# First stage of a language-model tower: where GpSimd waits for its embedding gathers

## The chip, the core and the metric

The kernel runs on one core of a Trainium2 chip. The metric is device microseconds of one execution. TensorE multiplies matrices (its weight loads overlap its matmuls), VectorE and ScalarE work on tiles, GpSimd issues the indirect DMAs that gather table rows, SyncE issues the plain DMAs. All DMAs of the core share 16 DMA engines.

## The reference, cut to what matters

```python
def _vgcn(word_emb, gv_ids, adj, W, b):
    ev = word_emb[gv_ids]
    H = jnp.einsum('bgh,bhd->bgd', adj, ev)
    g = H.mean(axis=1)
    return jax.nn.relu(g @ W.T + b)
...
emb = word_emb[input_ids] + pos_emb[:seq_len][None, :, :]
...
graph = jnp.concatenate([g1, g2, g3], axis=1)
...
x = jnp.concatenate([emb, graph], axis=2)
y = x @ W_proj.T + b_proj
...
h = _L0_tok_ref(...)
h = h + _L0_attn_ref(_layernorm(h, axis=-1), ...)
h = h + _L0_ffn_ref(_layernorm(h, axis=-1), ...)
```

There are 64 sequences of 128 tokens, the table has 30522 rows of 192 fp32, and three graphs each have a 128x128 adjacency and 128 node ids for every sequence. The first stage makes the token embeddings with their graph features, projects them and normalizes the rows. A long convolution over the sequence, a router and a feed-forward layer of 8 experts (two chosen for each token) follow.

## The kernel before, in words

The five engines each run a program of their own and meet by semaphores; the order on each engine is the order in which its code is written. The first stage takes the 64 sequences in 16 steps (`NQ`) of 4 (`Q`). Tiles that a step fills have two buffers, `p = i % 2`.

**GpSimd**, `gathers(i)`, lines 466 to 481: a step has 16 gathers of 128 rows each (96 KB): 4 of token embeddings into `emb_g` (line 472, semaphore `emb_in[p]`), then 4 of node embeddings into `ev_g` for each of the three graphs j = 0, 1, 2 (line 480, semaphores `ev_in[p][j]`). Before each group of four it waits until the four gathers that were issued two groups earlier have landed: 

```python
                    landed = emb_in[p] if j < 2 else ev_in[p][0]
                    if j > 0:
                        pool.wait_ge(landed, 16 * Q * (i // 2 + 1))
```

and at line 469, ahead of the next step's first group, for graph 1 of the step before. So behind each wait four gathers are still on their way. `after(pool, emb_t, i - 1)` and `after(pool, gvec, i - 1)` keep it from writing over a buffer that TensorE still reads (two steps back).

**TensorE**, `pair`, lines 599 to 607, in each step: `turn_embeddings` (8 transposes of `emb_g`, lines 567 and 568, when `emb_in[p]` is full), `column_means` of the next step's adjacencies (12 matmuls of 4 columns, line 560), `graph_vectors` (24 matmuls of one column, lines 578 and 579; 8 for each graph, behind a wait for that graph's `ev_in[p][j]`; the last one signals `gvec`), `graph_features` (6 matmuls, line 586), `project` (8 matmuls of 192 columns, lines 595 and 596). In fp32 each of these is run as more than one pass, so the trace counts more than the code. ScalarE copies between them, and VectorE normalizes the projected rows.

**The weights of the experts** are prepared beside this: once in two steps, behind the graph features of the odd step, ScalarE rounds one expert's weights to bf16 (`split_hi`, lines 797 and 798), VectorE makes the remainder (`split_lo`, lines 1012 and 1013), ScalarE's queue stores 1443 KB (line 324). When that store has landed, SyncE (lines 372 to 379) loads the next expert (line 363, 1344 KB) and then two steps' adjacencies (line 359, six DMAs of 256 KB).

After the 16 steps the convolution starts: it needs all rows, so it is behind the last projection and its normalization.

Of the kernel before, what the change touches and what calls it, by code (L numbers as in the profile page):

```python
# [8 lines left out]
GRAPHS, GD = 3, 16  # L9
# [4 lines left out]
Q = 4  # L14
# [36 lines left out]
def tower(nc, t, out):  # L51
    fp32, bf16, i32, u32 = mybir.dt.float32, mybir.dt.bfloat16, mybir.dt.int32, mybir.dt.uint32
    ALU, ACT, AX = mybir.AluOpType, mybir.ActivationFunctionType, mybir.AxisListType
    ctx = ExitStack()
    with ctx:  # L55
        def sb(name, shape, dt=fp32):
            return ctx.enter_context(nc.sbuf_tensor(name, shape, dt))

        def sem(name):
            return ctx.enter_context(nc.semaphore(name))  # L60
# [14 lines left out]
        def after(eng, semaphore, value):  # L75

            if not isinstance(value, int) or value > 0:
                eng.wait_ge(semaphore, value)

        def steps(eng, n, body, first=1, last=0):  # L80

            for it in range(first):
                body(it)
            with eng.Fori(first, n - last) as it:
                body(it)
            for it in range(n - last, n):
                body(it)
# [49 lines left out]
        adj_s = sb("adj_s", [128, 2, GRAPHS, Q, 128])  # L137
# [120 lines left out]
        adj_in = [sem(f"adj_in{p}") for p in range(2)]  # L258
        emb_in = [sem(f"emb_in{p}") for p in range(2)]
        ev_in = [[sem(f"ev_in{p}{j}") for j in range(GRAPHS)] for p in range(2)]  # L260
# [202 lines left out]

        @block.gpsimd
        def _(pool):
            def gathers(i):
                p = i % 2
                if i > 0:
                    pool.wait_ge(ev_in[1 - p][1], 16 * Q * ((i - 1) // 2 + 1))
                after(pool, emb_t, i - 1)  # L470
                for b in range(Q):
                    pool.indirect_dma_start(emb_g[:, p, b, :], None, t["word_emb"],
                                            bass.IndirectOffsetOnAxis(ap=ids_i[:, 0, i * Q + b:i * Q + b + 1], axis=0)).then_inc(emb_in[p], 16)
                after(pool, gvec, i - 1)
                for j in range(GRAPHS):
                    landed = emb_in[p] if j < 2 else ev_in[p][0]
                    if j > 0:
                        pool.wait_ge(landed, 16 * Q * (i // 2 + 1))
                    for b in range(Q):
                        pool.indirect_dma_start(ev_g[:, p, j, b, :], None, t["word_emb"],  # L480
                                                bass.IndirectOffsetOnAxis(ap=ids_i[:, 1 + j, i * Q + b:i * Q + b + 1], axis=0)).then_inc(ev_in[p][j], 16)

            pool.wait_ge(ids_in, 16)
            for i in range(NQ):
                gathers(i)


            def low(i, p):
                pool.wait_ge(ln_done, i + 1)
                after(pool, xn_t, i - 1)  # L490
                pool.sem_inc(pool_turn, 1)
                nc.gpsimd.tensor_copy(xn1[:, p, :].rearrange("p (b d) -> p b d", b=Q), xn[:, p, :, D0:D]).then_inc(xn1_ready, 1)  # L492
                pool.wait_ge(hi_done, i + 1)
                b = bass.ds(i * Q, Q)
                nc.gpsimd.tensor_tensor(xrow[:, b, D:D + D1], xn[:, p, :, D0:D], xrow[:, b, D0:D], ALU.subtract)
                nc.gpsimd.tensor_tensor(xrow[:, b, D + D1:2 * D], xn[:, p, :, 0:D0], xrow[:, b, 0:D0], ALU.subtract).then_inc(lo_done, 1)

            def lows(it):
                for p in range(2):
                    low(2 * it + p, p)  # L500

            steps(pool, NQ // 2, lows)

            def fetch(q):
                after(pool, hid, q - RX + 1)
                for h in range(2):
                    pool.indirect_dma_start(xg_f[:, q % RX, h, :], None, xtab_d,  # L507
                                            bass.IndirectOffsetOnAxis(ap=id_g[:, 2 * q + h:2 * q + h + 1], axis=0)).then_inc(xg_in[q % RX], 16)

            def add_rows(q):  # L510

                for h in range(2):
                    after(pool, scat[h], 16 * q)
                pool.wait_ge(yo_ready, q + 1)
                for h in range(2):
                    pool.indirect_dma_start(out, bass.IndirectOffsetOnAxis(ap=id_s[:, 2 * q + h:2 * q + h + 1], axis=0), yo[:, q % RX, h, :], None,  # L516
                                            compute_op=ALU.add).then_inc(scat[h], 16)


            pool.wait_ge(xrow_out, 16 * NG)  # L520
            pool.wait_ge(w_out, 16 * E)
            pool.wait_ge(ids_done, 1)
            for q in range(AHEAD):
                fetch(q)
            pool.wait_ge(h_out, 16 * (NG + 1))
            for q in range(NT):
                if q + AHEAD < NT:
                    fetch(q + AHEAD)
                if q >= 2:
                    add_rows(q - 2)  # L530
            for q in range(NT - 2, NT):
                add_rows(q)
# [365 lines left out]
        def _(dve):  # L898
# [110 lines left out]
            def split_lo(e):  # L1009
                dve.wait_ge(w_hi, e + 1)  # L1010
                hi_up, lo_up, _, hi_down, lo_down, _ = parts(blob)
                v.tensor_tensor(lo_up, wst[:, 0:WI], hi_up, ALU.subtract)
                v.tensor_tensor(lo_down, wst[:, WI:WE], hi_down, ALU.subtract).then_inc(w_lo, 1)
# [276 lines left out]
```

## Time and profile before

| | |
|---|---|
| median of 3 runs | 1081.44 us (1079.61 to 1084.97) |
| profiled execution | 1084.23 us, span 1082.1 us |
| mean granted TensorE clock | 0.809 |
| busy: TensorE matmuls | 934.4 us (86%) |
| busy: VectorE | 617.5 us (57%) |
| busy: ScalarE | 516.7 us (48%) |
| busy: GpSimd | 668.0 us (62%) |

The spans in the rows below are counted from the first instruction of the profiled execution. A timeline row has its start, its length, the engine (PE is TensorE, DVE is VectorE, ACT is ScalarE, POOL is GpSimd, SPq and ACTq are queues that issue DMAs), the line, the operation, and in brackets the idle time of the engine before it and what ended it; "issue" means that nothing in the profile was waited for. A gather's row on GpSimd is the work of issuing it; its transfer goes on after it. "To landing" is counted from the start of the issuing instruction to the semaphore that tells that all has arrived. Matmul ends are modelled, so two rows that overlap by a few tenths of a microsecond run one behind the other.

### The profile page before, as it was taken

How to read it: one execution, taken by the hardware profiler on the slowest of the kernel's cores; microseconds unless marked ns; L12 is line 12 of the kernel's file. 1: busy time of each engine (PE TensorE's matmuls, PEld its weight loads, DVE VectorE, ACT ScalarE, POOL GpSimd, SP SyncE). 2: the span in 40 equal slices, each digit the busy share in tenths (PEclk: the TensorE clock that was granted, in tenths of full speed). 3: DMA queues.
4: the chain of work that ended last, by engine and by line, in shares of the span. 5: the costliest groups of instructions: out<-in, count | busy, mean ns of one | idle time of the engine just before them, and what ended most of it. 6: DMA issues, size and time to landing. Idle time of an engine off the chain costs nothing. (4 is left out here: it accounts for less than half of the span.)

```text
span 1082.1 us, 22903 instructions
## 1 busy us (share of the span) xinstructions
PE 934.4 (86%) x7666; PEld 893.2 (83%) x7666; DVE 617.5 (57%) x2089; ACT 516.7 (48%) x1211; POOL 668.0 (62%) x592
## 2 busy tenths in 40 slices
PE   2999999999999849488467999999899999999991
PEld 0999999999999849488446999889889989999991
DVE  3056745665557553787684566556555556566661
ACT  2022232213222425478275666666566666666660
POOL 6767777677676000145005788778678878878864
PEclk9967655665566669755558999999999999999996
DMA  6427547357275349304933534754664463334442
GB/s 219 138 67 240 178 143 243 117 193 241 68 240 175 86 128 286 95 1 117 278 127 82 135 59 63 190 136 62 162 166 63 61 161 62 61 58 63 60 50 30
DMA packets 99384, 138.08 MB, mean 128 GB/s; under 512 B 13283, under 2 KB 81030, under 8 KB 97254
## 3 DMA queue, kind: packets, MB, share of 16 engines
q0 software_dynamic: 39552, 53.26, 25.4%
q1 hardware_dynamic: 58742, 73.39, 22.0%
q10 hardware_dynamic: 1008, 10.34, 2.6%
q8 instruction: 50, 0.82, 0.3%
q14 instruction: 32, 0.26, 0.1%
HBM read 98.13 MB, written 38.82 MB: 127 GB/s over the span
## 5 line engine op out<-in xcount | busy, mean ns | idle before, releaser
L889 ACT ACTIVATE Hs<-bank,U 128x256 bf16<-128x256 f32 x426 | 213.6, 501 | 175.6 <-PE bank L721 175.6
L516 POOL DMA_INDIRECT out<-Hs,id_s x142 | 237.4, 1672 | 76.1 <-issue 72.0
L1210 DVE TENSOR_TENSOR Hs<-Hs 128x512 bf16<-128x512 f32 x213 | 147.5, 693 | 171.8 <-ACT Hs L890 168.2
L480 POOL DMA_INDIRECT ev_g<-in_word_emb,ids_i x192 | 189.8, 988 | 73.1 <-issue 53.4
L890 ACT ACTIVATE Hs<-bank,U 128x256 f32<-128x256 f32 x426 | 216.0, 507 | 0.0
L736 PE MATMUL bank<-U,Hs 128*128 128x192 bf16 x852 | 210.0, 247 | 0.3 <-issue 0.3
L738 PE MATMUL bank<-U,Hs 128*128 128x192 bf16 x852 | 208.8, 245 | 0.0
L737 PE MATMUL bank<-U,Hs 128*128 128x192 bf16 x852 | 208.5, 245 | 0.0
L507 POOL DMA_INDIRECT blob<-xtab_d,id_g x142 | 143.8, 1013 | 102.4 <-DVEq L1194 51.4
L717 PE MATMUL bank<-blob,U 128*128 128x256 bf16 x426 | 116.6, 274 | 14.5 <-issue 12.5
L718 PE MATMUL bank<-blob,U 128*128 128x256 bf16 x426 | 116.7, 274 | 0.0
L719 PE MATMUL bank<-blob,U 128*128 128x256 bf16 x426 | 116.7, 274 | 0.0
L720 PE MATMUL bank<-blob,U 128*128 128x256 bf16 x426 | 116.6, 274 | 0.0
L721 PE MATMUL bank<-blob,U 128*128 128x256 bf16 x426 | 116.6, 274 | 0.0
L579 PE MATMUL bank<-cs,ev_g 128*128 128x1 f32 x384 | 99.2, 328 | 0.0
L578 PE MATMUL bank<-cs,ev_g 128*128 128x1 f32 x384 | 98.1, 325 | 0.0
L579 PEld LDWEIGHTS bank<-cs,ev_g 128*128 128x128 f32 x384 | 93.7, 299 | 0.0
L578 PEld LDWEIGHTS bank<-cs,ev_g 128*128 128x128 f32 x384 | 92.2, 295 | 0.0
L492 POOL COPY adj_s<-ev_g 128x256 f32<-128x256 f32 x16 | 6.4, 400 | 125.6 <-ACT ev_g L836 124.9
L737 PEld LDWEIGHTS bank<-U,Hs 128*128 128x128 bf16 x852 | 83.6, 98 | 0.0
L736 PEld LDWEIGHTS bank<-U,Hs 128*128 128x128 bf16 x852 | 82.8, 97 | 0.5 <-issue 0.5
L738 PEld LDWEIGHTS bank<-U,Hs 128*128 128x128 bf16 x852 | 82.6, 97 | 0.0
(183 smaller groups left out, 1769.4 us busy)
## 6 DMA issues: line engine op xcount, KB each, us to landing
adj_s<-in_adj SPq DMA_DIRECT2D x48, 256.0 KB, 7.7
ev_g<-kpad_d SPq DMA_DIRECT2D x24, 512.0 KB, 5.8
U<-blob_d SPq DMA_DIRECT2D x14, 771.0 KB, 4.9
wst<-in_wsrc SPq DMA_DIRECT2D x8, 1344.0 KB
blob_d<-blob ACTq DMA_DIRECT2D x7, 1443.0 KB, 5.6
U<-blob_d SPq DMA_DIRECT2D x14, 672.0 KB, 4.4
xtab_d<-U SPq DMA_DIRECT2D x4, 1552.0 KB, 9.0
out<-Hs SPq DMA_DIRECT2D x4, 1536.0 KB, 11.6
```

Source lines behind the costliest of these rows:

```text
L480: pool.indirect_dma_start(ev_g[:, p, j, b, :], None, t["word_emb"], bass.IndirectOffsetOnAxis(ap=ids_i[:, 1 + j, i * Q + b:i * Q + b + 1], ...
L507: pool.indirect_dma_start(xg_f[:, q % RX, h, :], None, xtab_d, bass.IndirectOffsetOnAxis(ap=id_g[:, 2 * q + h:2 * q + h + 1], axis=0)).the ...
L516: pool.indirect_dma_start(out, bass.IndirectOffsetOnAxis(ap=id_s[:, 2 * q + h:2 * q + h + 1], axis=0), yo[:, q % RX, h, :], None, compute_ ...
L578: mm(bank[3][:, k:k + 1], ev_g[:, p, j, b, 0:D0], cs[:, p, k:k + 1], start=True, stop=True)
L579: last = mm(bank[3][:, 16 + k:17 + k], ev_g[:, p, j, b, D - 128:D], cs[:, p, k:k + 1], start=True, stop=True)
L718: mm(ps, hi[:, a], x2, start=False, stop=False)
L736: mm(ps, hh[w][:, f, n], hi[:, c], start=f == 0, stop=False)
L737: mm(ps, hh[w][:, f, n], lo[:, c], start=False, stop=False)
L738: last = mm(ps, hl[w][:, f, n], hi[:, c], start=False, stop=f == FC - 1)
L889: f(hh[w][:, d, :], ps, ACT.Gelu, bias=bi[:, d:d + 1])
L890: last = f(hf[w][:, d, :], ps, ACT.Gelu, bias=bi[:, d:d + 1])
L1210: last = v.tensor_tensor(hl[w][:, c:c + 2, :], hf[w][:, c:c + 2, :], hh[w][:, c:c + 2, :], ALU.subtract)
```

## The change

In `gathers` all three kinds of waits for landed gathers go, and others take their place. After the four token gathers and the four of graph 0, GpSimd waits until these eight have landed; after the eight of graphs 1 and 2 it waits until those have landed. The waits for `emb_t` and `gvec` stay. The diff also defines a helper, `row_sums`, that nothing calls; it is left out here.

```diff
             def gathers(i):
                 p = i % 2
-                if i > 0:
-                    pool.wait_ge(ev_in[1 - p][1], 16 * Q * ((i - 1) // 2 + 1))
                 after(pool, emb_t, i - 1)
                 for b in range(Q):
                     pool.indirect_dma_start(emb_g[:, p, b, :], None, t["word_emb"],
                                             bass.IndirectOffsetOnAxis(ap=ids_i[:, 0, i * Q + b:i * Q + b + 1], axis=0)).then_inc(emb_in[p], 16)
                 after(pool, gvec, i - 1)
                 for j in range(GRAPHS):
-                    landed = emb_in[p] if j < 2 else ev_in[p][0]
-                    if j > 0:
-                        pool.wait_ge(landed, 16 * Q * (i // 2 + 1))
                     for b in range(Q):
                         pool.indirect_dma_start(ev_g[:, p, j, b, :], None, t["word_emb"],
                                                 bass.IndirectOffsetOnAxis(ap=ids_i[:, 1 + j, i * Q + b:i * Q + b + 1], axis=0)).then_inc(ev_in[p][j], 16)
+                    if j == 0:
+                        pool.wait_ge(emb_in[p], 16 * Q * (i // 2 + 1))
+                        pool.wait_ge(ev_in[p][0], 16 * Q * (i // 2 + 1))
+                for j in (1, 2):
+                    pool.wait_ge(ev_in[p][j], 16 * Q * (i // 2 + 1))
```

No instruction but waits moves. GpSimd's order in the third step (i = 2) of the kernel before, with the semaphores that each instruction waits for (the digits are p and j):

```order
L472 DMA emb_g<-in_word_emb,ids_i 128x192 [waits emb_t,ev_in11]
L472 DMA emb_g<-in_word_emb,ids_i 128x192 x3
L480 DMA ev_g<-in_word_emb,ids_i 128x192 [waits gvec]
L480 DMA ev_g<-in_word_emb,ids_i 128x192 x3
L480 DMA ev_g<-in_word_emb,ids_i 128x192 [waits emb_in0]
L480 DMA ev_g<-in_word_emb,ids_i 128x192 x3
L480 DMA ev_g<-in_word_emb,ids_i 128x192 [waits ev_in00]
L480 DMA ev_g<-in_word_emb,ids_i 128x192 x3
```

The same step of the changed kernel, where lines 472 and 480 have become 480 and 485:

```order
L480 DMA emb_g<-in_word_emb,ids_i 128x192 [waits emb_t,ev_in12,ev_in11]
L480 DMA emb_g<-in_word_emb,ids_i 128x192 x3
L485 DMA ev_g<-in_word_emb,ids_i 128x192 [waits gvec]
L485 DMA ev_g<-in_word_emb,ids_i 128x192 x3
L485 DMA ev_g<-in_word_emb,ids_i 128x192 [waits ev_in00,emb_in0]
L485 DMA ev_g<-in_word_emb,ids_i 128x192 x7
```

The first gather of a step now waits for both later graphs of the step before, and the ninth for the eight ahead of it; the thirteenth waits for nothing.

## Rows read from the trace of the kernel before

**Rows 1.** Waits of TensorE from 27 to 377 us: total us, times, longest.

```profile
PE bank L595 <- ACT xt L783: 13.6, 16, 0.9
PE bank L586 <- ACT gt_s L781: 5.5, 16, 0.3
PE bank L560 <- DVE kT L953: 3.0, 1, 3.0
```

**Rows 2.** Waits of GpSimd from 0 to 377 us.

```profile
POOL ev_g L480 <- issue: 53.4, 175, 0.4
...
POOL ev_g L480 <- PE bank L579: 12.1, 7, 3.1
POOL ev_g L480 <- DMA emb_g<-in_word_emb,ids_i: 4.5, 4, 2.5
...
POOL ev_g L480 <- DMA ev_g<-in_word_emb,ids_i: 1.9, 2, 1.5
```

**Rows 3.** Timeline of TensorE: single matmuls at the steps' edges.

```profile
31.87 0.45 PE L567 MATMUL bank<-ident,emb_g 128*128 128x128 f32 x1
...
58.09 0.42 PE L567 MATMUL bank<-ident,emb_g 128*128 128x128 f32 x1
...
71.46 0.57 PE L579 MATMUL bank<-cs,ev_g 128*128 128x1 f32 x2
...
364.73 0.56 PE L578 MATMUL bank<-cs,ev_g 128*128 128x1 f32 x2
...
367.71 0.57 PE L579 MATMUL bank<-cs,ev_g 128*128 128x1 f32 x2
...
376.41 0.49 PE L596 MATMUL bank<-wp,xt 112*128 112x192 f32 x2
```

**Rows 4.** Line 480 from 0 to 377 us: duration ns and landing us, min/median/max.

```profile
L480 POOL DMA_INDIRECT ev_g<-in_word_emb,ids_i x192: 940/946/2436, 8.3 to 345.9; - x192
...
DMA to landing us min/median/max: 2.6/2.6/3.0
```

**Rows 5.** Timeline of GpSimd: the first gather, and the first wait for graph 0.

```profile
3.12 1.13 POOL L472 DMA_INDIRECT emb_g<-in_word_emb,ids_i  x1 [2.69 <-DMA ids_i<-in_ids]
...
19.59 0.94 POOL L480 DMA_INDIRECT ev_g<-in_word_emb,ids_i  x1 [1.45 <-DMA ev_g<-in_word_emb,ids_i]
```

**Rows 6.** Timeline of GpSimd: token gathers of step 4, the wait for them, the last gather.

```profile
88.80 1.01 POOL L472 DMA_INDIRECT emb_g<-in_word_emb,ids_i  x1 [0.30 <-issue]
...
92.84 0.95 POOL L472 DMA_INDIRECT emb_g<-in_word_emb,ids_i  x1 [0.30 <-issue]
...
101.26 0.94 POOL L480 DMA_INDIRECT ev_g<-in_word_emb,ids_i  x1 [2.47 <-DMA emb_g<-in_word_emb,ids_i]
...
345.86 0.98 POOL L480 DMA_INDIRECT ev_g<-in_word_emb,ids_i  x1 [0.31 <-issue]
```

**Rows 7.** Token gathers issued from 88 to 93 us (step 4): to landing.

```profile
DMA to landing us min/median/max: 7.2/8.0/8.2
```

**Rows 8.** All gathers of line 480 from 0 to 377 us, by line: busy us, mean ns.

```profile
L480 POOL DMA_INDIRECT ev_g<-in_word_emb,ids_i x192 | 189.8, 988 | 73.1 <-issue 53.4 <-PE bank L579 12.1 <-DMA emb_g<-in_word_emb,ids_i 4.5
```

**Rows 9.** Timeline of SyncE's DMA queue: expert loads (first and last of seven), adjacencies.

```profile
87.33 0.33 SPq L363 DMA_DIRECT2D wst<-in_wsrc  x1
...
89.34 3.74 SPq L359 DMA_DIRECT2D adj_s<-in_adj  x6
...
345.75 0.33 SPq L363 DMA_DIRECT2D wst<-in_wsrc  x1
```

**Rows 10.** DMA from 87.3 to 100.6 us: queue, packets, MB, share of 16 engines.

```profile
q1 hardware_dynamic: 1267, 3.00, 69.8%
q0 software_dynamic: 484, 0.98, 21.9%
```

**Rows 11.** Busy us by engine in two stretches, then granted TensorE clock, DMA share, GB/s.

```profile
79.00:85.60 6.60, 6.60 (x59) 6.58 (x57) 5.98 (x19) 2.69 (x6) 5.38 (x5) 1.00 0.62 224
87.00:95.00 8.00, 7.63 (x36) 7.46 (x35) 6.71 (x31) 0.25 (x2) 6.17 (x7) 0.50 0.83 248
```

More of the change, by code:

```diff
@@ L465, in _, with row_sums @@
         def _(pool):
+            def row_sums(n, part):
+                a = adj_s[:, n % 2, :, :, :]
+                if part == 0:
+                    pool.wait_ge(adj_in[n % 2], 16 * GRAPHS * (n // 2 + 1))
+                    nc.gpsimd.tensor_tensor(a[:, :, 0:2, :], a[:, :, 0:2, :], a[:, :, 2:4, :], ALU.add).then_inc(half_sums, 1)
+                else:
+                    pool.wait_ge(half_sums, n + 1)
+                    nc.gpsimd.tensor_tensor(a[:, :, 0, :], a[:, :, 0, :], a[:, :, 1, :], ALU.add).then_inc(summed, 1)
             def gathers(i):
                 p = i % 2
-                if i > 0:
-                    pool.wait_ge(ev_in[1 - p][1], 16 * Q * ((i - 1) // 2 + 1))
                 after(pool, emb_t, i - 1)
```

## The prediction

> **What bounds the first stage now.** I read the waits of TensorE first, since its matmuls fill most of the stage. From its first adjacency work to its last projection it waits for ScalarE's small copies and once for VectorE, 22.1 us in all, and not once for a gather [rows 1]. So TensorE sets the stage's end, which is the end of the last projection: 376.41 + 0.49 = 376.9 us [rows 3]. What follows (normalization, then the convolution, which needs all rows) hangs on that point, so I count a microsecond there as a microsecond of the kernel.
>
> Then GpSimd, which the change touches. A gather is 0.946 us of issuing [rows 4] and 53.4 / 175 = 0.305 us to the next [rows 2], a pitch of 1.25 us; 16 of them are 20.0 us a step. Its waits for landed gathers are rare: 4.5 + 1.9 us in the whole stage. It even waits 12.1 us for TensorE to free buffers [rows 2]. The reason is in the landing times: a gather lands 2.6 us after its issue began [rows 4], and the old wait asks for gathers that lie four issues, 5 us, back. Its lead at the end: the last gather is issued at 345.86 [rows 6], lands 2.6 later at 348.5, and is first needed by the 17th graph-vector matmul at 364.73 [rows 3]. **Lead: 16.2 us.** A change on GpSimd costs nothing until it has used that up.
>
> **The change, part by part.**
>
> *Waits removed.* They end at once nearly always, so at most 6.4 us could come back [rows 2], and the new waits ask for more than they did. Gain: 0.
>
> *Waits added.* The new waits stand directly behind the eighth gather, so its whole flight lies open. From the last issue of a batch to the next one: 2.6 us to landing, plus the reaction. For the reaction: the gather issued at 92.84 landed at most 8.2 us later, at 101.0 [rows 7], and the gather that waited for it started at 101.26 [rows 6]; I take 0.25. A batch of eight takes 7 x 1.25 + 2.6 + 0.25 = 11.6 us instead of 10.0, a step 23.2 instead of 20.0. Behind the waiting GpSimd stand only more gathers; who waits for those is TensorE.
>
> Of a gather's flight the Trainium skill ("DMA: Bandwidth & Descriptors", Anatomy of one DMA on the gpsimd path) says about 2.0 us fixed plus bytes over 436 GB/s; an estimate by it for 96 KB is 2.2 us. The trace has 2.6, which decides; with 2.2 the 31 drains would cost 12 us less than below, inside my range.
>
> *Step 0.* It begins at 3.12 amid the initial loads. Its graph-0 gathers let go of a wait at 19.59 [rows 5]. Before, four more gathers had been issued meanwhile; now the ninth gather starts there. Second batch: 19.59 + 11.6 = 31.2, where step 1 begins.
>
> *Steps 1 to 15.* 15 x 23.2 = 348, so without anything else GpSimd would be through at 379.2.
>
> *Slow issues.* Some issues take up to 2.44 us [rows 4]. Over line 480 the mean is 988 ns against a median of 946 [rows 4, 8]: 192 x 0.042 = 8 us. Before, the lead hid them. Bounds 0 (all fall into a drain) and 8; I take 6: 385.2.
>
> *The load bursts.* Seven times SyncE loads an expert and six adjacency blocks [rows 9]: 3.00 MB in 13.3 us, beside 0.98 MB of gathers [rows 10]. Gathers issued 1.5 to 5.5 us after such a burst began took 7.2 to 8.2 us to land [rows 6, 7, 9]. Before, the old waits let issuing go on, and one burst cost 2.47 us at the worst [rows 6]. Now it costs whatever it adds to the *last* gather of a batch: between 0 (the burst ends ahead of that issue) and 8.2 - 2.6 = 5.6 us. Where does it fall? The burst starts 15.3 us after the odd step's last graph vector: that matmul ends at 72.03 [rows 3], rounding and store follow, the load is issued at 87.33 [rows 9]. If TensorE now waits for the gathers, its last graph vector comes some 3.5 us after the odd step's last landing (graph 2's eight matmuls took from 364.73 to 367.71 + 0.57) [rows 3], so the burst starts 18.8 us after that landing. GpSimd's last gather of the even step is issued 0.25 + 11.6 + 8.75 = 20.6 us after it, that is 1.8 us into the burst, nearest to the row at 1.5 us, with 7 to 8 us of flight. That says 5; where TensorE runs a few us behind, that gather goes out ahead of the burst. I take 4 each: 7 x 4 = 28, bounds 0 and 39. GpSimd is through at 413.2, its last gather landed at 413.0.
>
> *Tail.* From the start of graph 2's matmuls of the last step to the end of the last projection: 376.9 - 364.73 = 12.2 us [rows 3], nothing of it hidden. New stage end: 425.2 us.
>
> **Sum.** 425.2 - 376.9 = +48.3 us. Check by the lead: the last landing moves from 348.5 to 413.0, by 64.5 us; 16.2 of them are absorbed. The profiled execution of 1084.2 becomes 1132.5; it lies 2.8 above the median of the runs shown, so on the median of 1081.4: **1130 us**. The later stages do not use these gathers; I cost them at nothing.
>
> TensorE must keep up with GpSimd, whose step is now 23.2 us and in even steps some 4 to 5 more. TensorE's steps now are (364.73 - 31.87) / 15.4, about 21.6 us, so it does, and it will wait a few us a step.
>
> **Rivals.**
>
> *1. The bursts stay hidden.* If they fall on the first gathers of a batch, the drain at its end is the usual one. For it: after the burst GpSimd was held for only 2.47 us. Against it: the timing above. +48.3 - 28 = +20, about 1102 us, and 1096 with the slow issues hidden too.
>
> *2. TensorE's clock.* The granted clock was 1.00 (2.4 GHz) from 79.0 to 85.6 us, after projection and transposes run back to back, and 0.50 (1.2 GHz) from 87 to 95, in the one-column matmuls [rows 11]. New idle time between projection and transposes could keep it from rising. A step whose matmuls all took the long form was step 0, 31.87 to 58.09: 26.2 us [rows 3]. Sixteen such, less the last step's missing column means (5.1 us), end at 31.87 + 419.2 - 5.1 = 446 us: +69, about 1150 us. It decides if most steps lose the faster stretch. The Trainium skill ("TensorE: Matmul & The Clock Gate", HAM oscillation) says just that of matmul bursts separated by waits for DMA: each starts at the lower level. Against it: the token gathers are the first four of their batch and land 5 us ahead of its drain, so projection and transposes can mostly stay back to back; and GpSimd's slower pace hides part of such a loss. So I hold it less likely.
>
> *3. Not slower: the lead absorbs it.* GpSimd has 16.2 us of lead and gives up 12.1 us of waiting for TensorE. If the drains were almost free, the added time would stay under the lead and TensorE would still set the end: 1081 us. The point from which it decides: 31 drains may add 16.2 / 31 = 0.5 us each. Against it: the shortest landing is 2.6 us [rows 4], 1.35 more than the pitch. It would need landings of under 1.6 us, which no row shows.
>
> *4. The change does nothing,* if the waits were met when reached. The order shows them on the ninth and first gathers, directly behind what they wait for; I give this little.
>
> **How the numbers follow.** Forecast (GpSimd becomes the bound, drains plus bursts at least in part; 1112 to 1142): 0.60. Rival 1 (1096 to 1112): 0.18. Rival 2 (1142 to 1155): 0.14. Rival 3: 0.05. Rival 4: 0.03. The range 1100 to 1146 leaves out rivals 3 and 4, about a quarter of rival 1 and half of rival 2, 0.2 together. About 0.5%, 5 us, is what a measurement of this kernel can tell from no change. Slower 0.93; same 0.06; faster 0.01, since no term shortens TensorE's work.
>
> **What would show it.** Right: TensorE gets waits for `emb_g` and `ev_g`, GpSimd's waits for TensorE vanish, and its gap ahead of every first and ninth gather is 1.9 us (2.6 + 0.25 - 0.95), with one of 5 to 7 us in even steps from step 2 on; the last projection ends near 425 us; from there on the profile is the old one, shifted. Rival 1: no long gaps, end near 397. Rival 2: granted clock near 0.50 through the stage, and TensorE not waiting for gathers. Wrong altogether: TensorE without waits for DMA and an unchanged end.

## The result, and the profile after

The change makes the kernel slower: 1152.03 us (median of 10 runs, 1146.41 to 1156.03) against 1082.14 us before (10 runs, 1074.3 to 1086.2). The ratio is 1.065, 95% interval 1.062 to 1.0679. Forecast were 1130 us and a range of 1100 to 1146: the direction was right, the time lies above the range. The profiled execution has a span of 1155.2 us.

TensorE's waits in the first stage, 27 to 450 us; total us, times, longest us. They answer to [rows 1]:

```profile
PE bank L588 <- DMA ev_g<-in_word_emb,ids_i: 53.7, 20, 6.5
PE bank L605 <- ACT xt L793: 13.6, 16, 0.9
PE bank L596 <- ACT gt_s L791: 5.5, 16, 0.3
```

The first row is new. TensorE waits 53.7 us for gathers, where it waited for none; the small waits for ScalarE are unchanged. GpSimd's waits up to 450 us answer to [rows 2]:

```profile
POOL emb_g L480 <- issue: 76.7, 62, 8.1
POOL ev_g L485 <- issue: 55.0, 176, 1.7
POOL ev_g L485 <- DMA ev_g<-in_word_emb,ids_i: 50.5, 16, 7.2
```

The 12.1 us of waiting for TensorE are gone: GpSimd is behind, not ahead. The first row needs care. Its 62 gaps hold the usual ones and the drains ahead of a step's first gather (a drain is the wait until all eight gathers of a batch have landed): "issue" with a longest of 8.1 us is a wait that the view could not attribute, because the semaphore that came last was not the one on the gather itself. The timeline shows such drains:

```profile
40.91 0.94 POOL L485 DMA_INDIRECT ev_g<-in_word_emb,ids_i  x1 [0.30 <-issue]
45.46 0.94 POOL L485 DMA_INDIRECT ev_g<-in_word_emb,ids_i  x1 [3.61 <-DMA ev_g<-in_word_emb,ids_i]
...
54.21 0.95 POOL L485 DMA_INDIRECT ev_g<-in_word_emb,ids_i  x1 [0.30 <-issue]
57.60 0.94 POOL L480 DMA_INDIRECT emb_g<-in_word_emb,ids_i  x1 [2.44 <-issue]
```

An ordinary drain is idle for 2.4 us, as at 57.60. Forecast was 1.9. The gather issued at 40.91 took 3.8 us to land; asked for that one gather, the trace answers:

```profile
DMA to landing us min/median/max: 3.8/3.8/3.8
```

So it had landed at 44.7, and the waiting gather started 0.75 us after that, not the 0.25 that the prediction took over from the row at 101.26 [rows 6]. The line of the new wait for graph 0 (line 489) tells why. It has instructions of its own, 16 of them; columns are duration in ns, then first and last start in us:

```profile
L489 POOLq EVENT_SEMAPHORE  x16: 17/17/17, 19.3 to 422.0; - x16
```

The last one is done at 422.0, and the gather behind it starts at 422.7. Two waits stand ahead of the ninth gather; one is carried by the gather, the other became an instruction ahead of it, and it is the one written later, for graph 0, that became the instruction.

The end of the stage, the last gathers and the last projection (timeline of TensorE), answers to [rows 3]:

```profile
429.13 0.59 PE L588 MATMUL bank<-cs,ev_g 128*128 128x1 f32 x2 [3.73 <-DMA ev_g<-in_word_emb,ids_i]
...
434.13 0.59 PE L588 MATMUL bank<-cs,ev_g 128*128 128x1 f32 x2 [1.43 <-DMA ev_g<-in_word_emb,ids_i]
...
446.25 0.70 PE L606 MATMUL bank<-wp,xt 112*128 112x192 f32 x2
```

The stage ends at 446.25 + 0.70 = 446.95 us instead of 376.9: +70.0 us, of the 73.1 us between the two profiled executions (the medians are 69.9 us apart). What follows takes 1155.2 - 446.95 = 708.2 us, against 1082.1 - 376.9 = 705.2.

One load burst, step 4: GpSimd's last gather of the step and the first of the next, and SyncE's load of an expert, which answers to [rows 9]:

```profile
133.08 1.02 POOL L485 DMA_INDIRECT ev_g<-in_word_emb,ids_i  x1 [0.30 <-issue]
141.56 0.94 POOL L480 DMA_INDIRECT emb_g<-in_word_emb,ids_i  x1 [7.46 <-issue]
```

```profile
130.47 0.33 SPq L363 DMA_DIRECT2D wst<-in_wsrc  x1
```

The last gather is issued 2.6 us into the burst (forecast: 1.8), and the drain behind it is idle for 7.46 us instead of 2.4: the burst costs 5.0 us here (forecast: 4, between 0 and 5.6).

### The profile page after: what moved, and what is told of

It is laid out like the page before. It is cut to its first block and busy times, and to the rows that moved or that the text cites. A ratio compares the mean times of both kernels' runs of the same rounds, so it can differ in the third digit from the quotient of the medians.

```text
span 1155.2 us, 22921 instructions
## 1 busy us (share of the span) xinstructions
PE 954.7 (83%) x7666; PEld 909.9 (79%) x7666; DVE 617.4 (53%) x2089; ACT 516.9 (45%) x1211; POOL 662.3 (57%) x592
## 5 line engine op out<-in xcount | busy, mean ns | idle before, releaser
L485 POOL DMA_INDIRECT ev_g<-in_word_emb,ids_i x192 | 184.1, 959 | 105.5 <-issue 55.0
L588 PE MATMUL bank<-cs,ev_g 128*128 128x1 f32 x384 | 103.8, 340 | 53.8 <-DMA ev_g<-in_word_emb,ids_i 53.7
L588 PEld LDWEIGHTS bank<-cs,ev_g 128*128 128x128 f32 x384 | 97.8, 312 | 55.6 <-DMA ev_g<-in_word_emb,ids_i 55.6
L480 POOL DMA_INDIRECT emb_g<-in_word_emb,ids_i x64 | 60.7, 948 | 81.7 <-issue 76.7
L589 PE MATMUL bank<-cs,ev_g 128*128 128x1 f32 x384 | 104.2, 341 | 0.0
L589 PEld LDWEIGHTS bank<-cs,ev_g 128*128 128x128 f32 x384 | 99.7, 317 | 0.0
L790 ACT ACTIVATE gt_s<-bank 128x12 f32<-128x12 f32 x16 | 2.9, 180 | 207.7 <-PE bank L589 207.7
L1000 DVE TENSOR_TENSOR ys<-bank,posb 128x384 f32<-128x384 f32 x32 | 16.3, 552 | 142.2 <-PE bank L606 142.2
L747 PEld LDWEIGHTS bank<-U,Hs 128*128 128x128 bf16 x852 | 83.6, 98 | 0.0
```

The source lines that it names most:

```text
L588: mm(bank[3][:, k:k + 1], ev_g[:, p, j, b, 0:D0], cs[:, p, k:k + 1], start=True, stop=True)
L589: last = mm(bank[3][:, 16 + k:17 + k], ev_g[:, p, j, b, D - 128:D], cs[:, p, k:k + 1], start=True, stop=True)
L747: mm(ps, hh[w][:, f, n], lo[:, c], start=False, stop=False)
```

## The experiments

Two theories stood against each other. By the **drain theory** GpSimd sets the stage's end, and the time is made of drains and bursts. By the **clock theory** (rival 2, whose price of 1150 us nearly matches the result) TensorE sets it, because idle time lowers its clock.

### One wait for each batch

```diff
                     if j == 0:
-                        pool.wait_ge(emb_in[p], 16 * Q * (i // 2 + 1))
                         pool.wait_ge(ev_in[p][0], 16 * Q * (i // 2 + 1))
-                for j in (1, 2):
-                    pool.wait_ge(ev_in[p][j], 16 * Q * (i // 2 + 1))
+                pool.wait_ge(ev_in[p][2], 16 * Q * (i // 2 + 1))
```

> Drain theory: GpSimd sets the stage's end, and 0.5 us of each drain comes from the second wait. In the changed kernel the next gather starts 0.75 us after the last landing, and its row holds the wait for the semaphore that was met long before; the one that lands last has an instruction of its own ahead of it. With one wait left for each batch, carried by the gather itself, the reaction should be 0.25 us as it was before the change, and 31 drains give back 31 x 0.5 = 15.5 us: about 1136 us. If the 0.75 us belongs to any drained GpSimd, the time stays at 1152. Clock theory (TensorE sets the end, because its clock is lower): 1152, since TensorE's work and the landings it waits for are nearly the same.

Measured: 1139.57 us, ratio to before 1.0555 (1.0506 to 1.0604). GpSimd's timeline shows the last gather of a step and the first of the next:

```profile
160.06 0.95 POOL L485 DMA_INDIRECT ev_g<-in_word_emb,ids_i  x1 [0.30 <-issue]
162.97 0.94 POOL L480 DMA_INDIRECT emb_g<-in_word_emb,ids_i  x1 [1.96 <-DMA ev_g<-in_word_emb,ids_i]
```

The drain is 1.9 to 2.0 us, as forecast, and the wait is now attributed to its DMA. The last projection ends at 435.13 + 0.84 = 435.97 us, 11.0 us earlier than in the changed kernel. That is less than 15.5, since other gaps grew: the mean issue of line 485 is 983 ns against 959 in the changed kernel, 192 x 0.024 = 4.6 us. The drain theory holds, with that correction.

### The same two waits in the other order

```diff
                     if j == 0:
-                        pool.wait_ge(emb_in[p], 16 * Q * (i // 2 + 1))
                         pool.wait_ge(ev_in[p][0], 16 * Q * (i // 2 + 1))
-                for j in (1, 2):
+                        pool.wait_ge(emb_in[p], 16 * Q * (i // 2 + 1))
+                for j in (2, 1):
                     pool.wait_ge(ev_in[p][j], 16 * Q * (i // 2 + 1))
```

> Both waits of a batch stay, only written in the other order, so that the semaphore that lands last is the one the gather carries. If the cost is where the last landing is waited for (an instruction of its own, then a gather that starts 0.74 us later), this is as good as one wait: about 1136 us, reaction 0.25 us. If it is the number of waits, nothing changes: 1152 us, reaction 0.75 us. Clock theory: 1152.

Measured: 1139.56 us, ratio 1.0555 (1.051 to 1.0599); the last projection ends at 434.9 us. GpSimd's timeline at a mid-step drain, and the landing of the gather issued at 39.97:

```profile
39.97 0.95 POOL L485 DMA_INDIRECT ev_g<-in_word_emb,ids_i  x1 [0.30 <-issue]
43.77 0.94 POOL L485 DMA_INDIRECT ev_g<-in_word_emb,ids_i  x1 [2.85 <-DMA ev_g<-in_word_emb,ids_i]
```

```profile
DMA to landing us min/median/max: 3.5/3.5/3.5
```

Landed at 43.5, next start at 43.77: 0.25 to 0.3 us. The 16 instructions now belong to the wait for the token gathers, which is written later here (line 489 of this kernel):

```profile
L489 POOLq EVENT_SEMAPHORE  x16: 17/17/17, 9.7 to 405.3; - x16
```

Two waits written in the other order cost as little as one. So it is not the number of waits; it is whether the semaphore that lands last sits on the gather or on an instruction ahead of it.

### TensorE's work cut, in both kernels

```diff
                 for j in range(GRAPHS):
                     k = p * KG + j * Q
-                    for r in range(Q):
-                        last = mm(bank[0][:, k:k + Q], adj_s[:, p, j, r, :], mean_w[:, :], start=r == 0, stop=r == Q - 1)
+                    last = mm(bank[0][:, k:k + Q], adj_s[:, p, j, 0, :], mean_w[:, :], start=True, stop=True)
```

On the changed kernel:

> The changed kernel with column means of the first quarter of the rows alone (3 matmuls a step instead of 12; nine are left out, so the outputs are those of other graph features). That takes 1.9 to 3.8 us a step from TensorE, 30 to 60 us over the stage. Drain theory: TensorE waits for gathers anyway, the end of the stage stays within 3 us, 1149 to 1153 us, and TensorE's waits for gathers grow by about what was cut. Clock theory: TensorE sets the end, so 30 to 60 us come off: 1092 to 1122 us.

On the kernel before:

> The same cut (nine of twelve matmuls of the column means left out) in the kernel before, as a control: there TensorE sets the end of the stage and GpSimd has 16.2 us of lead and 12.1 us of waits for TensorE. So the stage should shorten until GpSimd's issuing is the bound, by 20 to 28 us: 1054 to 1062 us. If the cut brought nothing here, its effect on the changed kernel would show nothing either.

In the changed kernel with the cut, TensorE's waits for gathers in the stage (total us, times, longest us):

```profile
PE bank L587 <- DMA ev_g<-in_word_emb,ids_i: 109.6, 29, 7.3
```

and its last projection in the timeline:

```profile
446.30 0.84 PE L605 MATMUL bank<-wp,xt 112*128 112x192 f32 x2
```

In the kernel before with the cut, the same row:

```profile
PE bank L577 <- DMA ev_g<-in_word_emb,ids_i: 28.5, 12, 4.2
```

and the last projection:

```profile
356.51 0.49 PE L595 MATMUL bank<-wp,xt 112*128 112x192 f32 x2
```

In the changed kernel the stage ends at 447.1 us, where it ended at 446.95; the work that was cut came back as waiting for gathers, 109.6 us instead of 53.7. In the kernel before the same cut ends the stage at 357.0 instead of 376.9, 19.9 us earlier, and TensorE begins to wait for gathers. So TensorE sets the end before the change, and not after it. The clock theory falls.

The whole times are 1142.58 and 1052.15 us, ratios 1.0595 (1.0547 to 1.0643) and 0.9735 (0.9681 to 0.9789). Both lie below what was expected of them (1149 to 1153 and 1054 to 1062), though the first one's stage end does not, and the second's 19.9 us are just short of the 20 that were expected at least. The difference is behind the stage: the rest takes 692.5 and 693.0 us in these two, where 708.2 and 705.2 are left without the cut. It loads blocks of expert weights (`U<-blob_d`, 771 KB) 9 times there and 14 times without the cut; with other graph features, other rows reach the router. That the missing loads make the rest shorter is argued, not shown: with the full result and 14 loads it took 696.1 us too, in the profiled execution with the waits in the other order. Stage ends are what these two compare.

### Half of the change

```diff
                 p = i % 2
+                if i > 0:
+                    pool.wait_ge(ev_in[1 - p][1], 16 * Q * ((i - 1) // 2 + 1))
                 after(pool, emb_t, i - 1)
...
-                for j in (1, 2):
-                    pool.wait_ge(ev_in[p][j], 16 * Q * (i // 2 + 1))
```

> Half of the change: the drain behind the eighth gather of a step stays, with its two waits; the one behind the sixteenth is replaced by the old wait for graph 1 of the step before. Drain theory: 16 drains instead of 31, and the seven load bursts, six of which met the last gathers of a step, are no longer waited out there. A GpSimd step is 20 + 2.6 + 0.75 - 1.25 = 22.1 us; from step 1 at 30.0 us that is 30 + 15 x 22.1 + 5 of slow issues + up to 2.5 for each burst, so 367 to 385 at the last landing, and 12.6 more to the last projection: 380 to 398 instead of 376.9, so 1085 to 1103 us. Clock theory: no clear half; TensorE's waits in the middle of a step are the same, so most of the loss stays, 1117 us or more.

Measured: 1111.97 us, ratio 1.0277 (1.0215 to 1.034); the stage ends at 404.8 us. That is 42 of the 70 us back, and 7 us beyond the upper end that was expected; the clock theory's 1117 or more lies above all four executions too (1107.73 to 1115.07), if by little. GpSimd's timeline at a mid-step drain shows a part of what was missed:

```profile
137.90 0.95 POOL L487 DMA_INDIRECT ev_g<-in_word_emb,ids_i  x1 [0.30 <-issue]
144.66 0.94 POOL L487 DMA_INDIRECT ev_g<-in_word_emb,ids_i  x1 [5.81 <-DMA ev_g<-in_word_emb,ids_i]
```

The burst that began at 130.19 now meets the eighth gather of the step. The idle time ahead of the ninth gathers is 62.7 us over the 16 steps. Of these 7.4 lie in step 0, and the 30.0 us that were expected for the start of step 1 (it was 30.7) hold them already. In steps 1 to 15 the 55.2 us left are 18.8 more than 15 ordinary drains of 2.43, where I had allowed the bursts at most 17.5. So a burst finds the drain that is there (the wait in step 3 was 7.38 us, 5 more than the ordinary one, where 2.5 were allowed), but this is little of the 7 us. Most of them are slow issues: in these steps the time above 0.946 us an issue adds up to 8.3 us and one gap of 1.70 us adds 1.4, where I had taken 5 for both.

### Smaller bursts

```diff
-                sp.dma_start(wst[:, :], t["wsrc"][bass.ds(e, 1), :, :].rearrange("e p x -> p (e x)")).then_inc(w_in, 16)
+                n = WE if isinstance(e, int) else 8
+                sp.dma_start(wst[:, 0:n], t["wsrc"][bass.ds(e, 1), :, 0:n].rearrange("e p x -> p (e x)")).then_inc(w_in, 16)
```

> The changed kernel with the loads of experts 1 to 7 cut to 8 columns (the weights of those experts are then left from the first, so outputs differ): a burst is 1.6 MB instead of 3.0. Drain theory: in the changed kernel the last gathers of a batch took up to 8.3 us to land in six even steps and in step 3, 31 us over the normal 2.6 in all; half of the burst gone should give back 15 to 31 us: 1121 to 1137 us. If the long landings came from the gathers' own batch of eight, nothing changes: 1152 us. Clock theory: 1152 us.

Measured: 1135.03 us, ratio to before 1.051 (1.0451 to 1.0569), 17 us less than the changed kernel. The same drain as at 141.56 above, here in GpSimd's timeline:

```profile
129.99 1.01 POOL L486 DMA_INDIRECT ev_g<-in_word_emb,ids_i  x1 [0.30 <-issue]
135.80 0.95 POOL L481 DMA_INDIRECT emb_g<-in_word_emb,ids_i  x1 [4.80 <-issue]
```

4.80 us idle instead of 7.46: about half of the burst's price went with half of its bytes. The stage ends at 428.08 + 0.49 = 428.6, 18.4 us earlier. So the long landings come from SyncE's loads. The later stages of this run see other expert weights, but its stage end moves by about the same amount as its time.

### VectorE adds the row groups

The control showed that nine of the twelve matmuls of TensorE's column means are worth 20 us before the change. This version keeps the old waits and the full result, and lets VectorE add the four row groups ahead of TensorE:

```diff
-                pe.wait_ge(adj_in[p], 16 * GRAPHS * n)
+                pe.wait_ge(summed, i + 1)
...
-                    for r in range(Q):
-                        last = mm(bank[0][:, k:k + Q], adj_s[:, p, j, r, :], mean_w[:, :], start=r == 0, stop=r == Q - 1)
+                    last = mm(bank[0][:, k:k + Q], adj_s[:, p, j, 0, :], mean_w[:, :], start=True, stop=True)
...
+            def row_sums(it, p):
+                a = adj_s[:, p, :, :, :]
+                dve.wait_ge(adj_in[p], 16 * GRAPHS * (it + 1))
+                v.tensor_tensor(a[:, :, 0:2, :], a[:, :, 0:2, :], a[:, :, 2:4, :], ALU.add)
+                fence()
+                v.tensor_tensor(a[:, :, 0, :], a[:, :, 0, :], a[:, :, 1, :], ALU.add).then_inc(summed, 1)
...
+                    row_sums(it + 1, 0)
                 rows(2 * it, 0)
...
+                    row_sums(it + 1, 1)
                 rows(2 * it + 1, 1)
```

> A version with the full result, on the old waits: VectorE, which waits 84 us in this stage for projections, adds the four row groups of a step's adjacencies in two instructions (768 and 384 columns of fp32, some 1.5 us by the row of 128x512 at 0.69 us), two steps ahead; TensorE then needs 3 matmuls for the column means instead of 12. If TensorE sets the end of the stage before the change and GpSimd has lead to spare, this brings what the control with nine matmuls left out brought, 20 us in the stage, less 0 to 10 us for sums that come late behind a load burst: 1060 to 1070 us. If GpSimd set the end (against the theory), or if the sums hold up the rows behind them on VectorE, nothing or a loss: 1080 or more.

Measured: 1064.95 us, ratio 0.9847 (0.9807 to 0.9887): 1.5% faster than the kernel before, a small gain, but clear of the noise. TensorE's waits in the stage:

```profile
PE bank L578 <- DMA ev_g<-in_word_emb,ids_i: 21.1, 11, 5.0
...
PE bank L560 <- DVE adj_s L1020: 13.3, 8, 4.6
```

and its last projection in the timeline:

```profile
360.04 0.65 PE L596 MATMUL bank<-wp,xt 112*128 112x192 f32 x2
```

The stage ends at 360.7 us, 16.2 earlier than before; of the control's 19.9 us a part is missing; the sums that come late (13.3 us of waits) are the likely reason.

## Why the prediction missed

**The mechanism held.** GpSimd became the bound; the lead of 16.2 us was used up; TensorE got waits for gathers, of `ev_g` alone and none for the `emb_g` that was also named; GpSimd's waits for TensorE vanished; the rest of the profile is nearly the old one, moved. The experiment with TensorE's work cut shows the bound itself.

**The step that failed: the drain's reaction.** The prediction's sum used "2.6 us to landing, plus the reaction", and for the reaction 0.25 us from a row of the old kernel. It measured 0.75. The row was sound but stood for another form: there a single wait, carried by the gather. The order in front showed two semaphores on the new ninth gather, and I priced them as one. 31 drains at 0.5 us more are 15.5 us, the largest part of what was missing. The two experiments with the waits show it: with the last landing on the gather the drain was the forecast 1.9 us, and the stage ended 11 to 12 us earlier.

The Trainium skill ("Perfetto Trace Analysis", Identifying Dependency Chains) says that an instruction that waits on multiple engines may get EventSemaphore instructions ahead of it, with the further waits. By the timelines of the Trainium skill ("Perfetto Trace Analysis", Per-engine timelines) an instruction of the sequencer alone holds the sequencer until its semaphores are met, and only then is the next one fetched and decoded, while a DMA that GpSimd issues is decoded first and then waits for its semaphores in a queue. The runs agree in direction: 0.75 us behind a separate instruction (the trace lists it under POOLq, GpSimd's sequencer), 0.25 to 0.3 us where the gather carries the wait. Which of these steps takes the 0.5 us, no run here shows.

**The bursts: right in kind, slightly small.** I took 7 x 4 = 28 us. Six met the last gather of an even step; the drains there idled for 7.46, 7.40, 6.84, 8.05, 7.22 and 4.30 us, and the one that began first met the middle of step 3 with 7.25, not the end of step 2 as forecast. Over seven ordinary drains of 2.43 that is 48.5 - 17.0 = 31.5 us: +3.5.

**Smaller terms.** Step 1's middle drain had 1.2 us extra (its eighth gather took 3.8 us, above), step 14's 0.8. Slow issues cost 2.5 us on line 485 (192 x (959 - 946) ns) and two gaps of 1.70 us added 2.8, together 5.3 where I took 6. The tail was 446.95 - 434.13 = 12.82 us, not 12.17. The sum of these is 15.5 + 3.5 + 1.2 + 0.8 - 0.7 + 0.7 = 21.0 of the 21.7 us between the forecast stage end, 425.2, and 446.95; where the last 0.7 lies was not traced.

**Rival 2 had nearly the right time for another reason.** The clock did fall: over the stage its granted share, a mean over its two levels of 0.50 and 1.00, is 0.61 where it was 0.65. The windows view over the stage, in the kernel before and, from the first adjacency work on, in the changed kernel (columns as in [rows 11]):

```profile
31.87:376.90 345.03, 325.93 (x1705) 322.15 (x1705) 191.50 (x809) 87.06 (x173) 230.33 (x234) 0.65 0.53 166
```

```profile
27.00:447.00 420.00, 347.04 (x1727) 341.15 (x1726) 190.92 (x810) 87.73 (x174) 231.53 (x243) 0.61 0.45 138
```

But TensorE was idle for 73 of these 420 us, and work taken from it left the stage's end where it was. That the price of 1150 us came so near is luck: a price that fits is no proof of its mechanism. The lower clock cost at most the 0.7 us of the tail here. What the Trainium skill ("TensorE: Matmul & The Clock Gate", HAM oscillation) says of matmul bursts between waits for DMA, that each starts at the lower level, agrees with the direction of the fall, 0.65 to 0.61.

**The range** was too narrow on the high side, since it gave the reaction no bounds of its own: at 0.75 us the sum would have had 15 us more at both ends.

## What to carry to other kernels

A wait for everything in flight lays the whole flight of the last transfer open each time it stands (here 2.6 us and up to 8.3 beside bulk loads, against a pitch of 1.25), where a wait for the group before last cost next to nothing (6.4 us in the whole stage); on a queue with little lead that soon becomes the bound. Where two waits must stand, write them so that the one that is met last is carried by the waiting instruction (in these kernels the one written first): here the order of two lines was worth some 12 us. And ask which transfers run at the moment of a drain: a burst that a rolling wait mostly absorbs (2.47 us at the worst before the change) cost a drain 4.5 us on average here.

## What the runs showed of the hardware that was not expected

The same two semaphore waits ahead of a gather cost 0.5 us more or less by their order (0.75 us from landing to the next issue in the changed kernel, 0.25 to 0.3 with the order turned). And in the changed kernel two of GpSimd's gaps inside a batch were 1.70 us instead of 0.30; with the waits in the other order there were none. They stand at the same two places, the second gather of step 7 and the eleventh of step 12, in the two other runs that keep all waits of the changed kernel (1.71 and 1.68 us with TensorE's work cut, 1.71 and 1.70 with smaller bursts). No run here tells where those come from.
